# Loading two weights of a gated graph network in 32-row blocks and turning them on VectorE

## The chip, the core and the metric

The kernel runs on one core of one Trainium2 chip. The metric is device time in microseconds (us), the median of several executions. TensorE (PE) multiplies; VectorE (DVE), ScalarE (ACT) and GpSimd (POOL) work on tiles in on-chip memory; SyncE (SP) issues the transfers.

## What is computed

For each of 16 graphs, x has 512 nodes of 256 features. The state h starts as the rectified layer norm of x, three gated steps follow, and x is added at the end. Both adjacency matrices are the same `adj`.

```python
h = x                                      # x here: relu(layernorm(x))
for _ in range(3):
    a_in  = einsum('nm,bmd->bnd', in_mat, h)
    a_out = einsum('nm,bmd->bnd', out_mat, h)
    av = concatenate([a_in, a_out], axis=-1)
    z  = sigmoid(lin(av, w3_w, w3_b) + lin(h, u3_w, u3_b))
    r  = sigmoid(lin(av, w4_w, w4_b) + lin(h, u3_w, u3_b))
    hv = tanh(lin(av, w5_w, w5_b) + lin(r * h, u5_w, u5_b))
    h  = (1.0 - z) * h + z * hv
```

`lin(v, W, b)` is v times W transposed, plus b. w3, w4 and w5 are 256 x 512, u3 and u5 are 256 x 256. Since both halves of `av` are equal, the kernel adds the two halves of w3, w4 and w5 once.

## The kernel before

Graphs are taken in pairs (two sets, 0 and 1), eight pairs in all. A pair goes through six slots: j = 0, 1 are step one of set 0 and set 1, j = 2, 3 step two, and so on. Slots 0 and 1 of the first pair are written out ahead of the loop (`opening`; slot 0 of pair 0 is `first`), and each engine's program is written by hand in its own order. Engines wait for each other by semaphores.

All products are made of three float32r passes: each operand is split into a high part (`_hi`, made by ScalarE as a copy) and a low part (`_lo`, made by VectorE as source minus high part), and hi·hi, hi·lo and lo·hi are summed. Weights have to lie transposed (`wT_hi`, `wT_lo`) for TensorE. In a slot TensorE does, in order: `aggregate` (adj times h, 24 matmuls), `hidden_part` (u3), w4 for r, w3 for z, and w5 as the first half of the candidate; `candidate_end` (u5 on r·h) stands at the start of the next slot. u3, w4, w3, w5 and u5 take 12 matmuls each.

Before the first slot, adj and the weights are prepared. `prepare(i)` stands on three engines: TensorE turns a weight by four 128x128 transposes into a PSUM bank, ScalarE copies the bank to the high part, VectorE makes the low part. `PREP` lists what is prepared, u3 ahead of slot 0 and w4, w3, w5 and u5 in it, right behind the aggregate. GpSimd adds the two halves of w4, w3 and w5 (`sum_halves`) and then computes the inverse deviation of set 1, which VectorE needs to normalise set 1 (`normalise(0, 1)`).

VectorE in slot 0 makes the low parts of the aggregate and of w4, w3 and w5, adds up biases (`gate_bias`), normalises set 1 to `h_first`, turns it by 32x32 blocks to `f_blocks` (`turn_first`), makes u5's low part, then rh = r·h, its low part, the sum for z, and the low part `hn_lo` of set 1. SyncE loads x, adj and all weights first, then the biases, copies x to `x_out` (`keep_x`), and then waits for `f_blocks`, which it writes to DRAM (`f_bounce`) and reads back as `f_feats`, the features-by-nodes form of set 1. ScalarE reads `f_feats` at the start of slot 1.

Of the kernel before, what the change touches and what calls it, by code (L numbers as in the profile page):

```python
# [20 lines left out]
def gated_graph_network(nc, x, adj, w3_w, w3_b, u3_w, u3_b, w4_w, w4_b, w5_w, w5_b, u5_w, u5_b, out):  # L21
    B, N, D = x.shape
    M = N // P
    C = D // P
# [3 lines left out]
    with ctx:  # L28
# [3 lines left out]
        def sem(name):  # L32
            return ctx.enter_context(nc.semaphore(name))
# [60 lines left out]
        normed = sem("normed")  # L94
        half_mean, half_stats, half_eps, half_rstd = (sem(n) for n in ("half_mean", "half_stats", "half_eps", "half_rstd"))
        first_hi, first_lo = sem("first_hi"), sem("first_lo")
        first_kept = sem("first_kept")
        first_turned, last_turned = sem("first_turned"), sem("last_turned")
        blocks_turned, blocks_stored, nodes_landed = sem("blocks_turned"), sem("blocks_stored"), sem("nodes_landed")
        firsts_turned, firsts_stored, feats_landed = sem("firsts_turned"), sem("firsts_stored"), sem("feats_landed")  # L100
# [24 lines left out]
        out_v = out.rearrange("(g s) (p m) d -> g s p m d", s=SETS, m=M)  # L125


        PREP = [("adj", m) for m in range(M)] + [(n, 0) for n in ("u3", "w4", "w3", "w5", "u5")]
        PREP_BANK = [4, 5, 6, 7, 4, 6, 7, 0, 1]
        BANK_FREE = {M: 1, M + 1: 3, M + 2: 4}  # L130
        FIRST_KEPT = {M + 3: 1, M + 4: 2}
        WARMING = 23
        SUMMED = ["w4", "w3", "w5"]
        BIASES = [u3_b, w4_b, w3_b, w5_b, u5_b]
# [1 line left out]
        def prep_parts(i):  # L136
            name, m = PREP[i]
            if name == "adj":
                return adjT_hi[:, m, :], adjT_lo[:, m, :]
            return (wT_hi[name][:, :, :].rearrange("p c d -> p (c d)"),  # L140
                    wT_lo[name][:, :, :].rearrange("p c d -> p (c d)"))


        def unit(p, j, c=C - 1):

# [77 lines left out]
        def _(sp):  # L223
            def load_weight(name, w):
                sp.dma_start(w_rows[name][:, :, :], w.rearrange("(c p) i -> p c i", p=P)).then_inc(w_loaded[name], 16)

            def load_x(p, s):
                sp.dma_start(x_in[s][:, :, :], x_v[p, s]).then_inc(x_loaded[s], 16)

# [70 lines left out]
            load_weight("w4", w4_w)  # L300
            load_x(0, 1)
            load_weight("w3", w3_w)
            load_weight("w5", w5_w)
            load_weight("u5", u5_w)
            for i, b in enumerate(BIASES):
                sp.dma_start(bias_cols[:, i, :], b.rearrange("(c p) -> p c", p=P),
                             allow_slow_non_contiguous=True).then_inc(bias_loaded, 16)
            for s in range(SETS):
                keep_x(0, s)
            pairs(sp, slot)  # L310
# [17 lines left out]
        @block.gpsimd  # L328
        def _(pool):
            pool.memset(ident[:, :], 0.0).then_inc(ident_zero, 1)  # L330
            pool.memset(minus_half[:, :], -0.5).then_inc(half_ready, 1)  # L331
            pool.wait_ge(ident_zero, 1)
            pool.affine_select(out=ident[:, :], in_=ident[:, :], compare_op=ALU.not_equal, fill=1.0, base=0,  # L333
                               pattern=[[-1, P]], channel_multiplier=1).then_inc(ident_ready, 1)
            pool.memset(minus_ident[:, :], 0.0).then_inc(minus_zero, 1)
            pool.wait_ge(minus_zero, 1)
            pool.affine_select(out=minus_ident[:, :], in_=minus_ident[:, :], compare_op=ALU.not_equal, fill=-1.0, base=0,
                               pattern=[[-1, P]], channel_multiplier=1).then_inc(minus_ready, 1)
            pool.wait_ge(half_ready, 1)

            def inverse_deviation(p, s):
                pool.wait_ge(eps_added, once(p, s))
                pool.tensor_tensor(rstd[s][:, :], var_eps[:, :], minus_half[:, :], ALU.pow).then_inc(rstd_ready, 1)

            def sum_halves(name):
                pool.wait_ge(w_loaded[name], 16)
                pool.tensor_tensor(w_rows[name][:, :, 0:D], w_rows[name][:, :, 0:D], w_rows[name][:, :, D:2 * D],
                                   ALU.add).then_inc(rows_summed, 1)

            pool.wait_ge(half_eps, 1)  # L350
            pool.tensor_tensor(rstd[0][:, 0:2], var_eps[:, 0:2], minus_half[:, 0:2], ALU.pow).then_inc(half_rstd, 1)
            pool.wait_ge(eps_added, 1)
            pool.tensor_tensor(rstd[0][:, 2:4], var_eps[:, 2:4], minus_half[:, 2:4], ALU.pow).then_inc(rstd_ready, 1)
            pool.wait_ge(first_lo, 2)
            sum_halves("w4")
            sum_halves("w3")
            sum_halves("w5")
            inverse_deviation(0, 1)
            with pool.Fori(0, PAIRS - 1) as p:
                for s in range(SETS):  # L360
                    inverse_deviation(p + 1, s)
# [3 lines left out]
        def _(pe):  # L365
# [52 lines left out]
            def prepare(i):  # L418
                name, m = PREP[i]
                dst = bank[PREP_BANK[i]]  # L420
                if name == "adj":
                    if m == 0:
                        pe.wait_ge(adj_loaded, 16)

                    cols = adj_rows[:, :, :].rearrange("q k (p m) -> q k m p", m=M)
                    for k in range(M):
                        last = pe.transpose(dst[:, k * P:(k + 1) * P], cols[:, k, m, :], ident[:, :])  # L427
                else:
                    if name in SUMMED:
                        pe.wait_ge(rows_summed, SUMMED.index(name) + 1)  # L430
                    else:
                        pe.wait_ge(w_loaded[name], 16)
                    if i in FIRST_KEPT:
                        pe.wait_ge(first_kept, FIRST_KEPT[i])
                    else:
                        pe.wait_ge(prep_hi, BANK_FREE[i])
                        pe.wait_ge(prep_lo, BANK_FREE[i])
                    for i_c in range(C):
                        for o_c in range(C):
                            last = pe.transpose(dst[:, i_c * D + o_c * P:i_c * D + (o_c + 1) * P],  # L440
                                                w_rows[name][:, o_c, i_c * P:(i_c + 1) * P], ident[:, :])
                last.then_inc(prep_turned, 1)
# [59 lines left out]
            def weights_split(i):  # L502
                pe.wait_ge(prep_hi, i + 1)
                pe.wait_ge(prep_lo, i + 1)
# [16 lines left out]
            def slot(p, j, opening, last):  # L521
# [17 lines left out]
                for c in range(C):  # L539
                    linear("w3", agg_z[c], c, a_hi, a_lo).then_inc(z_done, 1)  # L540
                if first:
                    weights_split(M + 4)
                else:
                    pe.wait_ge(cand_ready, unit(*before(p, j)))
                if last and j == UNITS - 1:
# [26 lines left out]
        def _(act):  # L572
# [5 lines left out]
            def relu(dst, src):  # L578
                return act.activation(dst, src, ACT.Relu)
# [16 lines left out]
            def keep_first_turned():  # L596

                for c in range(C):
                    act.wait_ge(hf0_lo_ready, c + 1)
                    relu(hf[0][:, c, :], turned[c][:, :]).then_inc(first_kept, 1)  # L600

            def take_first_half(p, s, c):
                relu(by_quarters(hf[s], c), feats_of(c))
# [8 lines left out]
            def take_hidden(p, j):  # L612
                s = j % SETS
                act.wait_ge(nodes_landed, HOP * hop_count(p, j - SETS))
                for t in range(2):
                    copy(by_blocks(hn_hi[s], t), nodes_by_chunk(t)).then_inc(hn_hi_ready, 1)

            def prepare(i):
                act.wait_ge(prep_turned, i + 1)
# [2 lines left out]
            def slot(p, j, opening, last):  # L622
# [17 lines left out]
                    act.wait_ge(agg_done, unit(p, j, c))  # L640
                    copy(a_hi[:, c, :], agg_z[c][:, :]).then_inc(a_hi_ready, 1)
                if first:
                    for i in range(M + 1, M + 4):
                        prepare(i)
                for c in range(C):
                    act.wait_ge(u_done, unit(p, j, c))
                    copy(u_kept[:, c, :], u_r[c][:, :]).then_inc(u_copied, 1)
                if first:
                    act.wait_ge(bias_ready, 3)
                for c in range(C):  # L650
                    act.wait_ge(r_done, unit(p, j, c))
                    act.activation(r_buf[:, c, :], u_r[c][:, :], ACT.Sigmoid,  # L652
                                   bias=gate_bias[:, 0, c:c + 1]).then_inc(r_ready, 1)
                if first:
                    prepare(M + 4)
                for c in range(C):
                    act.wait_ge(rh_ready, unit(p, j, c))
                    copy(rh_hi[:, c, :], rh[:, c, :]).then_inc(rh_hi_ready, 1)
# [46 lines left out]
        def _(dve):  # L705
# [95 lines left out]
            def take_hidden(p, j):  # L801
                s = j % SETS
                for t in range(2):
                    dve.wait_ge(hn_hi_ready, later(p, j, t))
                    low(by_blocks(hn_lo[s], t), nodes_by_chunk(t), by_blocks(hn_hi[s], t)).then_inc(hn_lo_ready, 1)

            def add_x(p, s):

                dve.wait_ge(x_copied[s], 16 * (p + 1))
                dve.sem_inc(dve_passed, 1)  # L810
                dve.wait_ge(nodes_landed, HOP * hop_count(p, UNITS - SETS + s))
                for t in range(2):
                    dve.tensor_tensor(by_blocks(x_out[s], t), nodes_by_chunk(t), by_blocks(x_out[s], t),
                                      ALU.add).then_inc(out_summed, 1)
# [41 lines left out]
            def slot(p, j, opening, last):  # L856
# [19 lines left out]
                if first or not opening:  # L876
                    split_aggregate(p, j)
                if first:
                    for i in range(M + 1, M + 4):
                        prepare(i)  # L880
                    dve.wait_ge(bias_loaded, 16 * len(BIASES))
                    for g, (b0, b1) in enumerate(((1, 0), (2, 0), (3, 4))):
                        dve.tensor_tensor(gate_bias[:, g, :], bias_cols[:, b0, :], bias_cols[:, b1, :],
                                          ALU.add).then_inc(bias_ready, 1)
                    normalise(0, 1)
                    turn_first(0, 1, fresh=True)
                if not last and j >= UNITS - SETS:
# [2 lines left out]
                if not last and j in (UNITS - SETS - 1, UNITS - SETS):  # L890
                    statistics(p + 1, j - (UNITS - SETS - 1))
                if first:
                    prepare(M + 4)
                for c in range(C):
                    dve.wait_ge(r_ready, unit(p, j, c))
                    dve.tensor_tensor(rh[:, c, :], r_buf[:, c, :], hf[s][:, c, :], ALU.mult).then_inc(rh_ready, 1)  # L896
# [68 lines left out]
```

## Time and profile before

| what | value |
|---|---|
| median of 3 runs | 933.48 us (933.38 to 933.53) |
| the profiled execution's own time | 933.35 us |
| its span | 931.6 us |
| TensorE busy | 926.9 us (100%), 4139 matmuls and transposes |
| VectorE busy | 704.4 us (76%) |
| ScalarE busy | 493.0 us (53%) |
| GpSimd busy | 24.2 us (3%) |
| granted TensorE clock | 1.000 |

The span is the time from the first to the last instruction on the core; the run's own time is 1.75 us longer, which lies around it. Matmuls are pipelined, so their durations overlap and the spacing of their starts is what a stretch of them costs. A wait shows as idle time of the engine just before an instruction, with what released it.

### The profile page before, as it was taken

The page shows a single profiled execution, that of the slowest core. Times are in us where ns is not written, and L with a number is a line of the kernel's source. Part 1 is how long each engine was busy: PE and PEld are TensorE (multiplying, and loading weights), DVE is VectorE, ACT ScalarE, POOL GpSimd, SP SyncE. Part 2 cuts the span into 40 slices and gives each one's busy share as a digit, 9 for nine tenths or more (in the row PEclk, how much of TensorE's full clock was granted, in tenths as well). Part 3 has the DMA queues.
Part 4 walks back from the last instruction along what each step waited for, and adds up shares of the span by engine and source line. Part 5 has one row for each costly group of instructions (what it writes and reads, how often), then busy time and mean ns, then how long its engine had stood idle before and what let it go on. Part 6 is the DMA issues. An engine that isn't in the chain of part 4 may idle for free.

```text
span 931.6 us, 12030 instructions
## 1 busy us (share of the span) xinstructions
PE 926.9 (100%) x4139; PEld 769.9 (83%) x4139; DVE 704.4 (76%) x1245; ACT 493.0 (53%) x814; POOL 24.2 (3%) x29
## 2 busy tenths in 40 slices
PE   9999999999999999999999999999999999999998
PEld 8888888888888888888888888888888888888887
DVE  7778877678777787778877688766887579875765
ACT  5655455555654455555554455555554555555543
POOL 3000000000000000000000000000000000000000
PEclk9999999999999999999999999999999999999999
DMA  6221332213322233232232313323233222332112
GB/s 233 84 91 52 124 142 91 90 68 133 115 90 100 78 115 113 90 113 89 91 135 80 122 72 105 130 76 112 90 113 128 75 90 90 125 123 67 46 46 91
DMA packets 55519, 93.55 MB, mean 100 GB/s; under 512 B 7248, under 2 KB 40528, under 8 KB 55376
## 3 DMA queue, kind: packets, MB, share of 16 engines
q1 hardware_dynamic: 55504, 93.35, 28.0%
q8 instruction: 9, 0.15, 0.1%
q14 instruction: 6, 0.05, 0.0%
HBM read 44.05 MB, written 40.89 MB: 91 GB/s over the span
## 4 chain that ended last, share of the span: by engine, by line
PE 100%; POOL 0%; DVE 0%; issue 0%; POOLq 0%
PE bank L370 98%; PE bank L468 1%; PE bank L554 1%; PE bank L427 0%; PE bank L440 0%; PE bank L383 0%; PE bank L392 0%; PE bank L414 0%; PE bank L406 0%; PE bank L401 0%; DVE x_out L832 0%; POOL ident L333 0%; POOL ident L330 0%; POOLq L333 0%; POOL minus_half L331 0%
## 5 line engine op out<-in xcount | busy, mean ns | idle before, releaser
L896 DVE TENSOR_TENSOR rh<-r_buf,hf 128x512 f32<-128x512 f32 x96 | 65.6, 691 | 131.7 <-ACT r_buf L652 131.7
L370 PE MATMUL bank<-adjT_hi,hn_hi 128*128 128x512 f32 x376 | 146.3, 389 | 0.0
L370 PE MATMUL bank<-adjT_lo,hn_hi 128*128 128x512 f32 x376 | 146.3, 389 | 0.0
L370 PE MATMUL bank<-adjT_hi,hn_lo 128*128 128x512 f32 x376 | 146.3, 389 | 0.0
L676 ACT ACTIVATE cand<-bank,gate_bias 128x512 f32<-128x512 f32 x94 | 64.9, 690 | 97.8 <-PE bank L370 97.8
L576 ACT ACTIVATE a_hi<-bank 128x512 fp32r<-128x512 f32 x96 | 56.7, 592 | 110.9 <-PE bank L370 108.7
L652 ACT ACTIVATE r_buf<-bank,gate_bias 128x512 f32<-128x512 f32 x96 | 66.2, 690 | 68.7 <-PE bank L370 68.7
L711 DVE TENSOR_TENSOR a_lo<-bank,a_hi 128x512 fp32r<-128x512 f32 x96 | 65.5, 683 | 43.9 <-ACT a_hi L576 43.9
L576 ACT ACTIVATE u_kept<-bank 128x512 f32<-128x512 f32 x96 | 57.4, 598 | 73.2 <-PE bank L370 73.2
L839 DVE TENSOR_TENSOR cand<-z_buf,cand 128x512 f32<-128x512 f32 x94 | 62.9, 670 | 26.8 <-ACT cand L676 26.7
L370 PEld LDWEIGHTS bank<-adjT_lo,hn_hi 128*128 128x128 f32 x376 | 70.6, 188 | 14.7
L370 PEld LDWEIGHTS bank<-adjT_hi,hn_lo 128*128 128x128 f32 x376 | 70.6, 188 | 14.7
L370 PEld LDWEIGHTS bank<-adjT_hi,hn_hi 128*128 128x128 f32 x376 | 70.6, 188 | 14.6
L370 PE MATMUL bank<-a_hi,w5T_lo 128*128 128x512 f32 (+1 forms) x196 | 75.4, 385 | 0.0
L370 PE MATMUL bank<-rh_hi,u5T_hi 128*128 128x512 f32 (+1 forms) x196 | 75.4, 385 | 0.0
L370 PE MATMUL bank<-rh_lo,u5T_hi 128*128 128x512 f32 (+1 forms) x196 | 75.4, 385 | 0.0
L370 PE MATMUL bank<-a_lo,w5T_hi 128*128 128x512 f32 (+1 forms) x196 | 75.4, 385 | 0.0
L370 PE MATMUL bank<-rh_hi,u5T_lo 128*128 128x512 f32 (+1 forms) x196 | 75.4, 385 | 0.0
L370 PE MATMUL bank<-a_hi,w5T_hi 128*128 128x512 f32 (+1 forms) x196 | 75.4, 385 | 0.0
L370 PE MATMUL bank<-hf_hi,u3T_hi 128*128 128x512 f32 x192 | 74.8, 389 | 0.0
L370 PE MATMUL bank<-hf_lo,u3T_hi 128*128 128x512 f32 x192 | 74.7, 389 | 0.0
L370 PE MATMUL bank<-hf_hi,u3T_lo 128*128 128x512 f32 x192 | 74.7, 389 | 0.0
(115 smaller groups left out, 1869.9 us busy)
## 6 DMA issues: line engine op xcount, KB each, us to landing
h_bounce<-h_blocks SPq DMA_DIRECT2D x47, 512.0 KB, 2.6
h_nodes<-h_bounce SPq DMA_DIRECT2D x188, 128.0 KB, 2.8
x_in<-in_x SPq DMA_DIRECT2D x16, 512.0 KB, 4.4
x_out<-x_in SPq DMA_DIRECT2D x16, 512.0 KB, 2.8
f_bounce<-f_blocks SPq DMA_DIRECT2D x15, 512.0 KB, 2.6
f_feats<-f_bounce SPq DMA_DIRECT2D x60, 128.0 KB, 2.8
out<-x_out SPq DMA_DIRECT2D x14, 512.0 KB, 2.7
w_rows<-in_L_gnn_w_w SPq DMA_DIRECT2D x3, 512.0 KB, 8.1
```

The source lines that it names most:

```text
L370: last = pe.matmul(dst[:, :], w, m, start=start and i == 0, stop=stop and i == len(passes) - 1, skip_group_check=onto)
L468: done = pe.matmul(agg_z[c][:, :], hn[0][:, m, c * P:(c + 1) * P], adjT[:, m, :], start=m == 0 and hn is hn_hi and adjT is adjT_hi, stop=last)
L554: pe.transpose(turned[0][:, 0:P], ident[:, :], ident[:, :])
L576: return act.activation(dst, src, ACT.Copy)
L652: act.activation(r_buf[:, c, :], u_r[c][:, :], ACT.Sigmoid, bias=gate_bias[:, 0, c:c + 1]).then_inc(r_ready, 1)
L676: act.activation(cand[:, c, :], cand_ps[c][:, :], ACT.Tanh, bias=gate_bias[:, 2, c:c + 1]).then_inc(cand_ready, 1)
L711: return dve.tensor_tensor(dst, src, f32(hi), ALU.subtract)
L839: dve.tensor_tensor(cand[:, c, :], z_buf[:, c, :], cand[:, c, :], ALU.mult).then_inc(zc_ready, 1)
L896: dve.tensor_tensor(rh[:, c, :], r_buf[:, c, :], hf[s][:, c, :], ALU.mult).then_inc(rh_ready, 1)
```

## The change

w5 and u5 leave `PREP`. SyncE issues the biases earlier, and then fetches w5 in 16 and u5 in 8 transfers. Each takes 32 partitions; in a partition it puts 8 runs of 32 elements, and it places the 32x32 blocks of the weight where they belong in the transposed matrix, so that what is left to do is to turn every 32x32 block in place. VectorE does that with one block transpose for each weight (`turn_weight`), into `cand`, a tile that is free until the end of slot 0. ScalarE and VectorE split from there (`split_blocks`). TensorE waits for both weights' parts before its first use of w5. The semaphore `first_kept`, for which TensorE's w5 and u5 transposes waited, is gone.

```diff
-        PREP = [("adj", m) for m in range(M)] + [(n, 0) for n in ("u3", "w4", "w3", "w5", "u5")]
-        PREP_BANK = [4, 5, 6, 7, 4, 6, 7, 0, 1]
+        PREP = [("adj", m) for m in range(M)] + [(n, 0) for n in ("u3", "w4", "w3")]
+        PREP_BANK = [4, 5, 6, 7, 4, 6, 7]
         BANK_FREE = {M: 1, M + 1: 3, M + 2: 4}
-        FIRST_KEPT = {M + 3: 1, M + 4: 2}
+        BY_BLOCKS = ["w5", "u5"]
...
+            def load_by_blocks(name, w, halves):
+
+                blocks = w.rearrange("(b o) (h c q i) -> h c q o b i", o=32, h=halves, c=C, i=32)
+                for h in range(halves):
+                    for c in range(C):
+                        for q in range(4):
+                            part = w_rows[name][32 * q:32 * q + 32, c, h * D:(h + 1) * D]
+                            sp.dma_start(part.rearrange("p (b i) -> p b i", i=32),
+                                         blocks[h, c, q]).then_inc(w_loaded[name], 16)
...
             load_weight("w3", w3_w)
-            load_weight("w5", w5_w)
-            load_weight("u5", u5_w)
             for i, b in enumerate(BIASES):
                 sp.dma_start(bias_cols[:, i, :], b.rearrange("(c p) -> p c", p=P),
                              allow_slow_non_contiguous=True).then_inc(bias_loaded, 16)
+            load_by_blocks("w5", w5_w, 2)
+            load_by_blocks("u5", u5_w, 1)
             for s in range(SETS):
                 keep_x(0, s)
...
             def sum_halves(name):
-                pool.wait_ge(w_loaded[name], 16)
+                pool.wait_ge(w_loaded[name], 16 * (2 * 4 * C if name in BY_BLOCKS else 1))
...
                 if first:
-                    weights_split(M + 4)
+                    pe.wait_ge(blocks_hi, len(BY_BLOCKS))
+                    pe.wait_ge(blocks_lo, len(BY_BLOCKS))
...
+            def split_blocks(name):
+                src, hi, lo = block_parts(name)
+                act.wait_ge(weight_turned, BY_BLOCKS.index(name) + 1)
+                copy(hi, src).then_inc(blocks_hi, 1)
...
+            def turn_weight(name):
+
+                if name in SUMMED:
+                    dve.wait_ge(rows_summed, SUMMED.index(name) + 1)
+                else:
+                    dve.wait_ge(w_loaded[name], 16 * 4 * C)
+                dve.transpose(block_parts(name)[0].rearrange("p (c b i) -> p c b i", c=C, i=32),
+                              w_rows[name][:, :, 0:D].rearrange("p c (b i) -> p c b i", i=32)).then_inc(weight_turned, 1)
+
+            def split_blocks(name):
+                src, hi, lo = block_parts(name)
+                dve.wait_ge(blocks_hi, BY_BLOCKS.index(name) + 1)
+                low(lo, src, hi).then_inc(blocks_lo, 1)
...
                         dve.tensor_tensor(gate_bias[:, g, :], bias_cols[:, b0, :], bias_cols[:, b1, :],
                                           ALU.add).then_inc(bias_ready, 1)
+                    for name in BY_BLOCKS:
+                        turn_weight(name)
                     normalise(0, 1)
                     turn_first(0, 1, fresh=True)
...
                 if first:
-                    prepare(M + 4)
+                    for name in BY_BLOCKS:
+                        split_blocks(name)
```

This is VectorE's order in slot 0 before, from the low part of w3 on; the waits are semaphores.

```order
L711 TENSOR_TENSOR w3T_lo<-bank,w3T_hi 128x512 [waits prep_hi]
L711 TENSOR_TENSOR w5T_lo<-bank,w5T_hi 128x512 [waits prep_hi]
L883 TENSOR_TENSOR gate_bias<-bias_cols 128x2 [waits bias_loaded]
L883 TENSOR_TENSOR gate_bias<-bias_cols 128x2 x2
L761 TENSOR_SCALAR h_first<-x_in,mean_var,rstd 128x256 [waits rstd_ready]
L761 TENSOR_SCALAR h_first<-x_in,mean_var,rstd 128x256 x3
L780 STREAM_TRANSPOSE f_blocks<-h_first 128x2x2x4x32 [waits normed] x2
L711 TENSOR_TENSOR u5T_lo<-bank,u5T_hi 128x512 [waits prep_hi]
L896 TENSOR_TENSOR rh<-r_buf,hf 128x512 [waits r_ready] x2
```

The same place in VectorE's program of the changed kernel:

```order
L730 TENSOR_TENSOR w3T_lo<-bank,w3T_hi 128x512 [waits prep_hi]
L916 TENSOR_TENSOR gate_bias<-bias_cols 128x2 [waits bias_loaded]
L916 TENSOR_TENSOR gate_bias<-bias_cols 128x2 x2
L832 STREAM_TRANSPOSE cand<-w_rows 128x512 [waits rows_summed]
L832 STREAM_TRANSPOSE cand<-u_rows 128x512 [waits u5_loaded]
L780 TENSOR_SCALAR h_first<-x_in,mean_var,rstd 128x256 [waits rstd_ready]
L780 TENSOR_SCALAR h_first<-x_in,mean_var,rstd 128x256 x3
L799 STREAM_TRANSPOSE f_blocks<-h_first 128x2x2x4x32 [waits normed] x2
L730 TENSOR_TENSOR w5T_lo<-cand,w5T_hi 128x512 [waits blocks_hi]
L730 TENSOR_TENSOR u5T_lo<-cand,u5T_hi 128x512 [waits blocks_hi]
L932 TENSOR_TENSOR rh<-r_buf,hf 128x512 [waits r_ready] x2
```

Two block transposes now stand ahead of the normalising of set 1, the second waiting for u5's transfers, and both low parts stand together behind `f_blocks`.

SyncE's first issues of the changed kernel, up to the writing of `f_blocks` (`u_rows` and `w_rows` are the weights as loaded):

```order
L243 DMA x_in<-in_x 128x1024
L313 DMA adj_rows<-in_adj 128x2048
L230 DMA u_rows<-in_L_gnn_u_w 128x2x256
L230 DMA w_rows<-in_L_gnn_w_w 128x2x512
L243 DMA x_in<-in_x 128x1024
L230 DMA w_rows<-in_L_gnn_w_w 128x2x512
L319 DMA bias_cols<-in_L_gnn_u_b 128x2x1
L319 DMA bias_cols<-in_L_gnn_w_b 128x2x1 x3
L319 DMA bias_cols<-in_L_gnn_u_b 128x2x1
L239 DMA w_rows<-in_L_gnn_w_w 32x8x32 x16
L239 DMA u_rows<-in_L_gnn_u_w 32x8x32 x8
```

Where w5 and u5 stood as two issues ahead of the five biases, 24 issues now stand behind them, and `x_out` and `f_bounce` come after these.

## Rows read from the trace of the kernel before

**Rows 1.** The chain that ended last, in order: start us, us, what.
```profile
1.53 5.17 PE bank L554 x23
...
10.29 5.50 PE bank L468 x24
15.79 1.75 PE bank L440 x16
17.53 908.81 PE bank L370 x4032
```

**Rows 2.** Instructions in time: start us, us; TensorE's first weight load for w5.
```profile
25.32 0.19 PEld L370 LDWEIGHTS bank<-a_hi,w5T_hi 128*128 128x128 f32 x1
```

**Rows 3.** SyncE's issues in order of time, from w4 on (nine of thirteen).
```profile
2.15 0.47 SPq L225 DMA_DIRECT2D w_rows<-in_L_gnn_w_w  x1
...
4.38 0.51 SPq L225 DMA_DIRECT2D u_rows<-in_L_gnn_u_w  x1
4.94 0.48 SPq L306 DMA_DIRECT2D bias_cols<-in_L_gnn_u_b  x1
5.46 1.72 SPq L306 DMA_DIRECT2D bias_cols<-in_L_gnn_w_b  x1
7.22 1.29 SPq L306 DMA_DIRECT2D bias_cols<-in_L_gnn_w_b  x1
8.55 1.15 SPq L306 DMA_DIRECT2D bias_cols<-in_L_gnn_w_b  x1
9.74 0.59 SPq L306 DMA_DIRECT2D bias_cols<-in_L_gnn_u_b  x1
10.37 1.32 SPq L233 DMA_DIRECT2D x_out<-x_in  x2
```

**Rows 4.** SyncE's issues at 22 to 27 us.
```profile
22.12 0.34 SPq L270 DMA_DIRECT2D f_bounce<-f_blocks  x1
24.88 1.76 SPq L277 DMA_DIRECT2D f_feats<-f_bounce  x4
```

**Rows 5.** DMA queue from 12.5 to 13.3 us, then from 26 to 28.2 us.
```profile
DMA packets 1075, 0.10 MB, mean 129 GB/s; under 512 B 987, under 2 KB 1072, under 8 KB 1075
q1 hardware_dynamic: 1075, 0.10, 102.8%
...
DMA packets 560, 0.51 MB, mean 232 GB/s; under 512 B 62, under 2 KB 560, under 8 KB 560
q1 hardware_dynamic: 560, 0.51, 73.2%
```

**Rows 6.** VectorE in order of time, 17.4 to 27.5 us.
```profile
17.43 0.68 DVE L711 TENSOR_TENSOR w4T_lo<-bank,w4T_hi 128x512 fp32r<-128x512 f32 x1
...
19.43 1.37 DVE L761 TENSOR_SCALAR h_first<-x_in,mean_var,rstd 128x256 f32<-128x256 f32 x4
20.73 1.30 DVE L780 STREAM_TRANSPOSE f_blocks<-h_first 128x512 f32<-128x512 f32 x2
24.23 0.69 DVE L711 TENSOR_TENSOR u5T_lo<-bank,u5T_hi 128x512 fp32r<-128x512 f32 x1 [2.21 <-ACT u5T_hi L576]
24.84 1.28 DVE L896 TENSOR_TENSOR rh<-r_buf,hf 128x512 f32<-128x512 f32 x2
26.22 1.29 DVE L711 TENSOR_TENSOR rh_lo<-rh,rh_hi 128x512 fp32r<-128x512 f32 x2
```

**Rows 7.** Transfers of h_nodes, 188 of them: issue to landing.
```profile
L263 SPq DMA_DIRECT2D h_nodes<-h_bounce x188: 303/429/644, 42.1 to 914.6; - x188
...
DMA to landing us min/median/max: 2.4/2.8/4.1
```

**Rows 8.** GpSimd in order of time, from 10 us on.
```profile
10.40 3.81 POOL L347 TENSOR_TENSOR w_rows<-w_rows 128x512 f32<-128x512 f32 x3 [3.25 <-DVE hn_lo L715]
15.44 1.02 POOL L343 TENSOR_TENSOR rstd<-var_eps,minus_half 128x4 f32<-128x4 f32 x1 [1.22 <-DVE var_eps L728]
```

**Rows 9.** ScalarE in order of time, around its first reading of f_feats.
```profile
29.83 0.69 ACT L676 ACTIVATE cand<-bank,gate_bias 128x512 f32<-128x512 f32 x1 [0.33 <-PE bank L370]
30.41 0.62 ACT L579 ACTIVATE hf<-f_feats 128x512 f32<-128x512 f32 x1
```

More of the change, by code:

```diff
@@ L96, in gated_graph_network @@
         first_hi, first_lo = sem("first_hi"), sem("first_lo")
-        first_kept = sem("first_kept")
+        blocks_hi, blocks_lo, weight_turned = sem("blocks_hi"), sem("blocks_lo"), sem("weight_turned")
         first_turned, last_turned = sem("first_turned"), sem("last_turned")
@@ L141, in prep_parts, with block_parts @@
                     wT_lo[name][:, :, :].rearrange("p c d -> p (c d)"))
+        def block_parts(n):
+            return (cand[:, BY_BLOCKS.index(n), :], wT_hi[n][:, :, :].rearrange("p c d -> p (c d)"),
+                    wT_lo[n][:, :, :].rearrange("p c d -> p (c d)"))
         def unit(p, j, c=C - 1):
@@ L432, in prepare @@
                         pe.wait_ge(w_loaded[name], 16)
[L433 to L437, printed above, removed]
+                    pe.wait_ge(prep_hi, BANK_FREE[i])
+                    pe.wait_ge(prep_lo, BANK_FREE[i])
                     for i_c in range(C):
@@ L599, in keep_first_turned @@
                     act.wait_ge(hf0_lo_ready, c + 1)
-                    relu(hf[0][:, c, :], turned[c][:, :]).then_inc(first_kept, 1)
+                    relu(hf[0][:, c, :], turned[c][:, :])
             def take_first_half(p, s, c):
@@ L642, in slot @@
                 if first:
-                    for i in range(M + 1, M + 4):
+                    for i in range(M + 1, len(PREP)):
                         prepare(i)
@@ L649, in slot @@
                     act.wait_ge(bias_ready, 3)
+                if first:
+                    for name in BY_BLOCKS:
+                        split_blocks(name)
                 for c in range(C):
@@ L653, in slot @@
                                    bias=gate_bias[:, 0, c:c + 1]).then_inc(r_ready, 1)
-                if first:
-                    prepare(M + 4)
                 for c in range(C):
@@ L878, in slot @@
                 if first:
-                    for i in range(M + 1, M + 4):
+                    for i in range(M + 1, len(PREP)):
                         prepare(i)
@@ L892, in slot @@
                 if first:
-                    prepare(M + 4)
+                    for name in BY_BLOCKS:
+                        split_blocks(name)
                 for c in range(C):
```

## The prediction, made before the change was timed

> **What bounds the kernel now.** I read the chain that ended last first. From 1.53 us to its last half microsecond it runs on TensorE alone: 23 warming transposes, the preparation, and then 4032 matmuls of one line in 908.81 us, 0.225 us each [rows 1]. In that stretch no wait stands in the chain, so TensorE is the bound, and an edit changes the time in two ways only: by instructions taken off TensorE, and by a wait put before one of them. The change lies in the first 30 us. There I read SyncE's issues, the DMA queue, and then VectorE and GpSimd in order of time, since they feed TensorE's first use of w5.
>
> **What is removed.** Eight of the 16 transposes of 128x128 in the second preparation stretch (four for w5, four for u5). The 16 took 1.75 us [rows 1], 0.109 us each, so 0.87 us goes. TensorE then reaches its first use of w5 0.87 us sooner: the weight load for it, with all before it unstalled, began at 25.32 us [rows 2], and would begin at 24.45. What lies between has room: the low part of w4 was split by 18.1 us [rows 6], and w4 is used 24 matmuls ahead of w5, some 5.4 us. Nothing else can be gained: minus 0.87 us is the floor of the whole change.
>
> **What is added: transfers.** w5 comes in 16 transfers of 32 partitions with 8 runs of 128 bytes each, u5 in 8 more. That is 256 packets a transfer and, over 16 DMA engines, 16 packets for each engine, as a whole weight (256 rows) or a bias (256 elements) made before. When do they issue? SyncE issued steadily up to the first bias; the second, third and fourth then took 1.72, 1.29 and 1.15 us each [rows 3], although all have the form of the first, which took 0.48. I read this as a queue that takes only so many packets ahead: issues go on when older ones drain. In the new order two weights are gone from ahead of the biases, and the first two block transfers stand where the last two biases stood, with as many packets ahead of them. So the second block transfer should end its issue where the fifth bias did, at 10.33 us. By then w3 has drained and the biases are next; they drain fast, so the other 22 are limited by issue or by their own packets.
>
> *Issue.* Four short transfers went out in 1.76 us, 0.44 each [rows 4]; the six from w4 to the first bias went from 2.15 to 5.42 us, 0.54 each [rows 3]. Between these I take 0.50: 22 x 0.50 = 11.0 us, so issue ends at 21.3 and the last starts at about 20.85.
>
> *Packets.* 128 bytes do not occur in the trace. Nearest below are the biases: from 12.5 to 13.3 us 1075 packets took 102.8% of 16 engines, 13.2 us of engine time; with the 88 larger ones at the price below this leaves 9 ns for one of 4 bytes [rows 5]. Nearest above are the 1 KB pieces: from 26 to 28.2 us 498 of them (560 less 62 tiny ones) took 25.8 us, 52 ns each [rows 5]. A straight line between gives 14 ns at 128 bytes, so a transfer of 16 packets an engine takes 0.23 us (bounds 0.14 and 0.83). I take 0.23, since 128 is near the lower end; issue at 0.50 is then the limit.
>
> The Trainium skill, DMA: Bandwidth & Descriptors, section Rules for kernel authors, warns that transfers under 64 KB pay mostly overhead, and these are 32 KB. Its table under Bandwidth, Measured, has 0.68 us for 4 KB and 0.95 us for 64 KB; by an estimate of 0.8 us from it, 24 transfers would take 19 us and not 12. The rows of this trace bear on it only with the bounds above.
>
> *Landing.* The fastest of the 188 like transfers, DRAM to 32 partitions, took 2.4 us from issue to landing, the median 2.8 [rows 7]. With little queued I take 2.4: u5 has landed at 23.25 us, w5 (its last issue starts near 16.8) at 19.2.
>
> **What is added: the chain behind them.** GpSimd's sum for w5 takes 1.27 us (three in 3.81) and was done at 14.2; now it ends near 20.5. The inverse deviation of set 1 stands behind it on GpSimd and moves from 15.44 to about 20.5, done by 21.5 [rows 8]. VectorE is the trouble. It turns w5 (near 20.5 to 21.2), and then waits in order for u5. Behind that wait stand the normalising of set 1, its block transposes, and only then the two low splits that TensorE waits for before it uses w5. The deviation at 21.5 is hidden by the wait for u5 at 23.25; without that cover it would itself start the normalising at 21.5.
>
> From u5's landing: start at 23.3; turning u5 0.65 (a block transpose of 128x512, half of the pair's 1.30); normalising 1.30 (19.43 to 20.73); the two block transposes 1.30; two low splits 1.29, as the pair rh_lo [rows 6]. That ends at 27.84 us. With 0.1 us to TensorE the weight load starts at 27.95 instead of 25.32: **plus 2.6 us**, a wait of 3.5 us of which 0.87 is the removed work. ScalarE's two high splits end by about 24.6 and are hidden; they push r's sigmoid back to about 26, ahead of rh.
>
> Does it grow afterwards? rh started 0.61 us after the u5 split started and rh_lo ended at 27.51 [rows 6], so from the end of the splits rh_lo needs 2.6 us; TensorE's 12 w5 matmuls give 12 x 0.227 = 2.7. It just fits. z and hn_lo add 2.4 us while TensorE does another 2.7: fits. The features of set 1 leave by way of SyncE when f_blocks is done, now at 26.5 instead of 22.03, 4.5 us later; the last f_feats issue began 0.44 before 26.64, landed by [rows 7] near 28.6, and ScalarE read them at 30.41 [rows 4, 9]: a slack of 1.8. All moves by 2.6, so the features are 1.9 later against it: the slack is just used up. No second wait, or a tenth or two, and ScalarE's next results have more room than that before TensorE. The x_out copies move back 11 us; their first reader is slots away. The loop is unchanged.
>
> Sum: 933.35 (the profiled run, span 931.6) + 2.6 = 935.95; the median of the three runs is 0.13 higher, so 936.1.
>
> **The rivals.**
> *Covered (not slower).* The forecast hangs on issue pace: with 0.44 a transfer the issue ends at 20.0, u5 lands at 22.0, and the net is +1.3; 934.8. Below 22.5 us for the landing the change is within 0.2% (1.87 us, about what a measurement of this kernel can tell from none), and below 20.6 the wait is gone and 932.6 stands. For it: f_feats went at 0.44. Against: every issue of 16 packets an engine took 0.43 to 0.59, plus 0.04 between.
> *Packets bind.* At 52 ns, 0.83 us a transfer, 24 from about 11.2 us end at 31.1; plus a landing tail of some 0.7 this is 31.8, 8.5 later: +11, 944.6. For it: short runs read from DRAM are not in the trace. Against: 4-byte ones drained at 9 ns.
> *The clock falls in the wait.* The warming transposes took 5.17 us, 0.225 each, right after TensorE had stood still for 1.53 us; the later ones took 0.109 [rows 1]. That is the ratio of 1.2 to 2.4 GHz, though the granted clock is printed as 1.00. If 3.5 us of idleness brings that back, with as long a slow stretch, half of 5.17 is lost: +2.6 more, 938.7. Against: nothing later in the trace shows an idle TensorE, so nothing shows it either way.
> The Trainium skill, TensorE: Matmul & The Clock Gate, section Why this matters for your kernels, advises against idle gaps between bursts of matmuls since the clock drops to half; the start in [rows 1] fits it, no wait in this trace tests it.
> *It does not do what it says.* If the eight transposes were hidden there would be no 0.87 to gain; the chain has them on it.
>
> **How the numbers follow.** Forecast, +1.9 to +4.8 without a change of clock: 0.47. Clock falls: 0.17. Packets bind, above +4.8: 0.11. Within 0.2%: 0.24 (0.05 of it with the wait gone altogether). Faster by over 0.2% is out of reach of 0.87 us: 0.01 for what I do not see. Slower is 0.47 + 0.17 + 0.11 = 0.75. The likeliest is 936.1, its own range 935.4 to 938.3. The 8-in-10 range goes from 934.4 (leaving out the lower part of the covered case, 0.1) to 941 (leaving out 0.1 at the top).
>
> **What would show it.** Right: eight preparation transposes for weights in that stretch instead of 16; a TensorE wait of 3 to 4 us on w5T_lo, and none later; 24 block issues about 0.5 us apart, the last starting near 21 us; VectorE idle up to 23 us and again none until the splits; matmul spacing 0.227 after the wait. Wrong: a spacing near 0.45 after it (clock); issue times above 0.8 us (packets bind); no wait (covered); or a second wait on hn_lo, rh_lo or the features.

## The result, and the profile after

| kernel | median us | lowest to highest | executions |
|---|---|---|---|
| before | 933.43 | 933.37 to 933.62 | 6 |
| changed | 938.59 | 938.01 to 939.72 | 6 |

The ratio is 1.0057, with a 95% interval from 1.0046 to 1.0067: the change makes the kernel slower by 5.16 us. The profiled execution of the changed kernel took 939.72 us, the longest of its six, with a span of 937.9 us and a mean granted clock of 0.996. So the sums below are made against 939.72 - 933.35 = 6.37 us.

The chain that ended last of the changed kernel (start us, us, what), beside [rows 1]:

```profile
21.65 0.45 SPq L239
...
22.14 0.45 SPq L239
...
22.63 2.10 DMA u_rows<-in_L_gnn_u_w
...
24.76 0.71 DVE cand L832
25.47 1.26 DVE h_first L780 x4
26.73 1.21 DVE f_blocks L799 x2
27.95 0.57 DVE w5T_lo L730
28.52 0.61 DVE u5T_lo L730
29.13 0.14 issue
29.27 903.40 PE bank L385 x3996
```

Before, the chain lay on TensorE from 1.53 us on. Now it lies on SyncE's issues until 22.63, on the last transfer of u5, and on five items of VectorE's program (nine instructions), one behind the other, before TensorE takes over. Behind 29.27 TensorE waits no more: in the whole profile its waits are these two (us in total, times, longest us), of which the second is the start of the kernel, as before.

```profile
PE bank L385 <- DVE u5T_lo L730: 4.4, 1, 4.4
PE bank L567 <- POOL ident L348: 1.5, 1, 1.5
```

TensorE's matmuls around the wait, in time (start us, us), and its granted clock in the stretches ahead of, in and behind it (us, busy, clock, DMA share, GB/s):

```profile
24.52 0.39 PE L385 MATMUL bank<-a_hi,w3T_lo 128*128 128x512 f32 x1
29.27 0.77 PE L385 MATMUL bank<-a_hi,w5T_hi 128*128 128x512 f32 x1 [4.35 <-DVE u5T_lo L730]
29.83 0.63 PE L385 MATMUL bank<-a_lo,w5T_hi 128*128 128x512 f32 x1
30.25 0.63 PE L385 MATMUL bank<-a_hi,w5T_lo 128*128 128x512 f32 x1
...
34.52 0.42 PE L385 MATMUL bank<-rh_hi,u5T_hi 128*128 128x512 f32 x1
34.78 0.40 PE L385 MATMUL bank<-rh_lo,u5T_hi 128*128 128x512 f32 x1
```

```profile
20.00:24.90 4.90, 4.90 (x22) 1.00 0.49 109
24.90:29.20 4.30, 0.01 (x1) 0.83 0.53 216
29.20:34.50 5.30, 5.24 (x12) 0.50 0.52 174
34.50:40.00 5.50, 5.50 (x25) 0.99 0.00 0
```

In the kernel before, the first w5 matmul stood here:

```profile
25.55 0.39 PE L370 MATMUL bank<-a_hi,w5T_hi 128*128 128x512 f32 x1
```

It now begins 3.72 us later. Then the 12 matmuls of w5 take 5.25 us (29.27 to 34.52), where at 0.227 apart they took 2.72: 2.53 us more, at a granted clock of 0.50, which is 1.2 GHz instead of 2.4. 3.72 + 2.53 = 6.25 of the 6.37 us. The loop behind it has its 0.227 spacing again.

### The profile page after: what moved, and what is told of

The parts are those of the page before. It is cut to its first block, busy times and chain, and to the rows that moved or that the text cites. A ratio compares the mean times of both kernels' runs of the same rounds, so it can differ in the third digit from the quotient of the medians.

```text
span 937.9 us, 12036 instructions
## 1 busy us (share of the span) xinstructions
PE 928.9 (99%) x4131; PEld 770.7 (82%) x4131; DVE 705.8 (75%) x1247; ACT 493.3 (53%) x814; POOL 24.3 (3%) x29
## 4 chain that ended last, share of the span: by engine, by line
PE 97%; SPq 2%; DVE 1%; DMA 0%; issue 0%
PE bank L385 96%; SPq L239 1%; SPq L319 0%; DMA u_rows<-in_L_gnn_u_w 0%; SPq L230 0%; DVE h_first L780 0%; DVE f_blocks L799 0%; SPq L243 0%; DVE cand L832 0%; PE bank L407 0%; DVE u5T_lo L730 0%; PE bank L429 0%; DVE w5T_lo L730 0%; PE bank L421 0%; PE bank L416 0%
```

## The experiments

Each was timed beside the kernel before, whose median was 933.46 to 933.50 us on the three occasions; experiment 6 has one execution.

**1. Keep TensorE busy in the wait.**

```diff
                 if first:
+                    for _ in range(36):
+                        pe.transpose(cand_ps[0][:, 0:P], ident[:, :], ident[:, :])
                     pe.wait_ge(blocks_hi, len(BY_BLOCKS))
```

> The changed kernel with 36 more transposes of the identity on TensorE (about 36 x 0.109 = 3.9 us) put just ahead of its wait for w5 and u5, so that TensorE is idle for well under a microsecond. Theory (the wait costs 3.7 us, and a slower clock behind it 2.5 us more): the wait's end stays where it is, near 29.2 us, the w5 matmuls come 0.227 us apart instead of 0.427, and the time falls by about 2.4 us, to 936.2. Rival (the 0.427 spacing comes from the operands, e.g. from VectorE and ScalarE working on the same tiles, not from the idle time): spacing and time stay, 938.6.

Measured: 936.49 us (936.45 to 936.60, 6 executions), ratio 1.0032 (1.0020 to 1.0045).

```profile
24.70 4.09 PE L555 MATMUL bank<-ident 128*128 128x128 f32 x36
28.55 0.48 PE L385 MATMUL bank<-a_hi,w5T_hi 128*128 128x512 f32 x1
28.86 0.40 PE L385 MATMUL bank<-a_lo,w5T_hi 128*128 128x512 f32 x1
29.10 0.40 PE L385 MATMUL bank<-a_hi,w5T_lo 128*128 128x512 f32 x1
```

With the same operands and the same neighbours the w5 matmuls are 0.23 apart again and the time is 2.1 us lower; 28.55 - 25.55 = 3.00 is what is left of the loss, and the time says 3.01. The granted clock was 1.00 through the 36 transposes and behind them. So the slow spacing comes from TensorE having had nothing to do, and useless work in the wait makes the kernel faster. In this profile w5's matmuls could also start 0.7 us earlier than in the first one; experiments 5 and 6 return to that.

**2. The same programs, the weights in two plain transfers.**

```diff
-            load_by_blocks("w5", w5_w, 2)
-            load_by_blocks("u5", u5_w, 1)
+            load_weight("w5", w5_w)
+            load_weight("u5", u5_w)
```

(and the counts waited for set to one transfer each)

> The changed kernel, but w5 and u5 come in one contiguous transfer each at the place of the 24, with VectorE's and ScalarE's programs unchanged; the placing of the 32x32 blocks is left out, so w5 and u5 are not the right matrices. Theory (the late landing of the block transfers is the whole cost; the longer program on VectorE is free): no TensorE wait, time 933.43 - 0.87 = 932.6. Rival (VectorE's two more block transposes and the low splits placed together already make TensorE wait): a wait of 1 us or more on w5T_lo or u5T_lo stays, time 933.5 or more.

Measured: 932.60 us (932.41 to 932.76, 10), ratio 0.9991 (0.9981 to 1.0000; the interval just reaches 1). TensorE has no wait behind the first 8 us. VectorE's rows are those of the changed kernel, from the block transposes on:

```profile
18.77 0.70 DVE L832 STREAM_TRANSPOSE cand<-w_rows 128x512 f32<-128x512 f32 x1
19.39 0.67 DVE L832 STREAM_TRANSPOSE cand<-u_rows 128x512 f32<-128x512 f32 x1
19.99 1.34 DVE L780 TENSOR_SCALAR h_first<-x_in,mean_var,rstd 128x256 f32<-128x256 f32 x4
21.24 1.30 DVE L799 STREAM_TRANSPOSE f_blocks<-h_first 128x512 f32<-128x512 f32 x2
22.46 0.65 DVE L730 TENSOR_TENSOR w5T_lo<-cand,w5T_hi 128x512 fp32r<-128x512 f32 x1
23.04 0.68 DVE L730 TENSOR_TENSOR u5T_lo<-cand,u5T_hi 128x512 fp32r<-128x512 f32 x1
```

Everything is split by 23.7, ahead of the 24.45 at which TensorE asks. The longer program on VectorE costs nothing by itself; the eight transposes are worth 0.88 us (0.87 forecast); the whole loss comes with the 24 transfers and with what has to wait for them.

**3. Issues or packets: 48 half transfers.**

```diff
-                            sp.dma_start(part.rearrange("p (b i) -> p b i", i=32),
-                                         blocks[h, c, q]).then_inc(w_loaded[name], 16)
+                            for b in (0, 4):
+                                sp.dma_start(part.rearrange("p (b i) -> p b i", i=32)[:, b:b + 4, :],
+                                             blocks[h, c, q][:, b:b + 4, :]).then_inc(w_loaded[name], 16)
```

(and the counts waited for doubled)

> The changed kernel with each block transfer cut in two (4 runs of 128 bytes a partition instead of 8): 48 transfers, the same packets and bytes. Theory (SyncE's issue pace of 0.495 us is the limit, a packet of 128 bytes costs an engine about 12.5 ns): 24 more issues, the last landing about 11.9 us later than 24.76, TensorE's wait longer by as much, time about 950. Rival (packets or bytes are the limit): the last landing moves by under 2 us, time under 941.

Measured: 948.63 us (948.17 to 949.22, 4), ratio 1.0163 (1.0146 to 1.0180). SyncE's block issues of this kernel in time:

```profile
8.45 16.33 SPq L240 DMA_DIRECT2D w_rows<-in_L_gnn_w_w  x32
24.82 7.55 SPq L240 DMA_DIRECT2D u_rows<-in_L_gnn_u_w  x16
```

u5 landed at 33.93 us, 9.2 later than in the first profile where 11.9 had been expected, and TensorE waited 13.47 us instead of 4.35. The last 16 issues are 0.475 us apart with half the packets each, where they were 0.495 apart with all of them (about 1 us over 48); the long issue (below) was 0.6 us shorter, and the second and third block issues, 0.68 and 1.31 us in the changed kernel, were 0.43 each here. The direction was right and the size too large: the time is 10.0 us above the changed kernel's, where 11.9 was expected. The pace of issue is the limit. The queue was not: in the changed kernel from 12 to 14.5 us, when issues were at full pace, it shows

```profile
DMA packets 1719, 0.21 MB, mean 83 GB/s; under 512 B 1719, under 2 KB 1719, under 8 KB 1719
q1 hardware_dynamic: 1719, 0.21, 53.6%
```

53.6% of 16 engines for 2.5 us, 21.4 us over 1719 packets: 12.5 ns each (the forecast's line gave 14).

**4. One part alone: only u5 by blocks.** w5 stays whole and on TensorE.

```diff
-        PREP = [("adj", m) for m in range(M)] + [(n, 0) for n in ("u3", "w4", "w3")]
-        PREP_BANK = [4, 5, 6, 7, 4, 6, 7]
+        PREP = [("adj", m) for m in range(M)] + [(n, 0) for n in ("u3", "w4", "w3", "w5")]
+        PREP_BANK = [4, 5, 6, 7, 4, 6, 7, 0]
...
-        BY_BLOCKS = ["w5", "u5"]
+        FIRST_KEPT = {M + 3: 1}
+        BY_BLOCKS = ["u5"]
```

> One part alone: only u5 comes in 8 block transfers and is turned by VectorE; w5 is loaded whole and turned by TensorE as before. Theory: the 8 issues start near 10 us and end near 14.5, u5 lands by 17, before VectorE comes to it at 19.5; no wait, and four transposes fewer: 933.43 - 0.44 = 933.0. Rival (turning ahead of the normalising delays set 1 and costs a wait in the next slot): a wait on hn_lo or the features, 933.5 to 934.5.

Measured: 933.03 us (932.88 to 933.37, 10), ratio 0.9995 (0.9986 to 1.0005). SyncE's eight issues lay between 9.63 and 14.75 us, and TensorE had no wait in slot 0 or 1. Set 1's `f_blocks` came 0.66 us later than before (22.69 for 22.03), and no wait followed from it.

**5 and 6. The long issue.** In the first profile the eleventh block issue took 2.04 us, all others from the fourth on 0.45:

```profile
14.13 0.45 SPq L239
...
14.63 2.04 SPq L239
...
16.71 0.45 SPq L239
```

I ran the changed kernel again, and with a dozen counter instructions on SyncE ahead of the blocks:

```diff
+            for _ in range(12):
+                sp.sem_inc(sp_passed, 1)
             load_by_blocks("w5", w5_w, 2)
```

> The changed kernel itself once more. What is asked: whether one issue among SyncE's 24 is long again (2.04 us at 14.63 in the first profile), and how long the slow matmul spacing lasts. Theory (both belong to the kernel): a long issue ending near 16.3 to 16.7 us, 10 to 14 matmuls at 0.427, time 938.0 to 939.7. Rival (the long issue was an accident of that run): 24 issues at the same pace, the wait 0.8 to 1.5 us shorter.

> The changed kernel with 12 more counter instructions on SyncE ahead of the first block transfer, to find what the long issue belongs to. Theory A (it is SyncE's own program being fetched, reached at a fixed instruction): the long issue comes several transfers earlier than the 12th, by time near 10 to 12 us. Theory B (it belongs to the time or to what another engine does, as the fetch on queue 8 near 14.8 us): it stays near 14.6 to 16.5 us, on whatever transfer stands there. Theory C (it belongs to the number of transfers issued): it stays on the 11th or 12th block transfer.

Measured: again 938.53 us (937.60 and 939.47, ratio 1.0055, 1.0036 to 1.0073), a long issue of 1.88 us at 14.55. With the counter instructions 939.17 us in one execution. Its long issue:

```profile
15.23 1.43 SPq L239 DMA_DIRECT2D w_rows<-in_L_gnn_w_w  x1
```

This was its 12th block. In the run with 36 transposes it was the 12th, at 15.10 us and 1.16 long, in the run with 48 transfers the 14th, at 14.84 and 1.40. So it belongs neither to a fixed place in SyncE's program nor to a count of transfers. In all eight profiles whose block issues reach that far it starts at 14.5 to 15.4 us and ends at 16.2 to 17.1. The time alone is not the cause either: in experiments 4 and 10 two `x_out` issues stand from 14.79 to 15.96 and from 14.92 to 16.08 us, and they take 0.53 and 0.59 us, as in the changed kernel at 23 us. One packet on the queue named instruction goes with it: it runs at 14.8 us in the changed kernel, inside the long issue, and inside it or within 0.2 us of its start in the other seven; in experiments 4 and 10 it runs at 16.5 and 15.9 us, when no issue follows for 6 us. This is what a fetch of program that holds up the next issue would look like, but no run moved that packet by itself, so the cause stays open. What the long issue costs is clear: 0.7 to 1.6 us of issue time.

**7. Half the filler.** 18 transposes instead of 36 in the edit of experiment 1.

> As the run with 36 transposes before the wait, with 18 (some 2.0 us), so that TensorE is idle for about 2.2 us instead of 4.4 or 0. Theory (the slow spacing comes when the idle time is long enough, and costs 2.4 us or nothing): the time is near 936.4 if 2.2 us are too short, near 938.6 if not; I expect 936.4 in most executions. Rival (the loss is in proportion to the idle time): about half of it, 937.5.

Measured: 936.40 us (935.92 to 936.55, 6), ratio 1.0032 (1.0020 to 1.0044), clock 1.00 in all six. Its profile has TensorE idle for 1.15 us ahead of w5 (24.76 + 2.13 to 28.04; less than the 2.2 I had reckoned, since the long issue was 1.18 us in this run and the transfers landed earlier) and the 0.23 spacing after it. Half the filler gives back as much as all of it; the loss is not in proportion. The other end says the same: in experiment 3, behind an idle time of 13.47 us, the 12 matmuls of w5 took 4.91 us (38.47 to 43.38), no more than the 5.25 behind 4.35.

**8. A version meant to beat both.** ScalarE issues u5's blocks in its idle first microseconds, SyncE only w5's; GpSimd computes the deviation ahead of w5's sum; VectorE turns u5 first and w5 behind `f_blocks`; ScalarE makes both high parts behind r. Shown is ScalarE's part:

```diff
             act.activation(warm[:, :], minus_half[:, 0:1], ACT.Sigmoid)
+            blocks = u5_w.rearrange("(b o) (c q i) -> c q o b i", o=32, c=C, i=32)
+            for c in range(C):
+                for q in range(4):
+                    act.dma_start(w_rows["u5"][32 * q:32 * q + 32, c, :].rearrange("p (b i) -> p b i", i=32),
+                                  blocks[c, q]).then_inc(w_loaded["u5"], 16)
```

> A version meant to beat both: u5's 8 block transfers are issued by ScalarE in its idle time before 7 us, SyncE issues only w5's 16; GpSimd computes set 1's deviation before w5's sum; VectorE turns u5 first and w5 behind f_blocks; ScalarE splits behind r. Theory: w5 lands near 20.7, is turned by 22.9, its low part is ready at 24.1, just ahead of TensorE's 24.45: no wait, 933.43 - 0.87 = 932.6. Rival (ScalarE's transfers take DMA time from adj, which TensorE's first transposes wait for, or w5 lands a microsecond later): +0.3 to +1.5 on that, 932.9 to 934.1.

Measured: 933.29 us (933.10 to 933.57, 11), ratio 0.9999 (0.9990 to 1.0008). No difference from the kernel before is shown, and the rival is what happened, in both its halves. The chain of this kernel at the start, its wait for adj (us in total, times, longest us), and the two hardware queues from 2 to 7 us, of which q10 is ScalarE's:

```profile
1.21 6.11 DMA adj_rows<-in_adj
7.32 0.04 issue
7.37 1.23 PE bank L441 x8
```

```profile
PE bank L441 <- DMA adj_rows<-in_adj: 1.4, 1, 1.4
```

```profile
q1 hardware_dynamic: 378, 1.64, 85.9%
q10 hardware_dynamic: 438, 0.05, 7.0%
```

adj lands 6.11 us after its issue began, and TensorE's first transposes of it start at 7.37. In all other profiles adj took 5.3 to 5.7 us and its transposes had begun by 6.94 (6.70 before); several of them have a shorter wait for adj too, so it is the later landing that counts, not the wait as such. ScalarE's issues are the only part of the edit that acts before 7 us, and SyncE's queue moved 1.64 MB in that stretch where it moved 1.85 before. Then w5's low part is only ready at 25.28, which costs 0.18 more: the first w5 matmul starts at 25.43, 0.82 later than the 24.61 of experiment 2. So nearly all of the 0.87 us that the eight transposes gave is lost again.

**9. What stands behind the wait on VectorE.**

```diff
-            sum_halves("w5")
             inverse_deviation(0, 1)
+            sum_halves("w5")
...
-                    for name in BY_BLOCKS:
-                        turn_weight(name)
                     normalise(0, 1)
                     turn_first(0, 1, fresh=True)
+                    for name in BY_BLOCKS:
+                        turn_weight(name)
```

> The changed kernel in another order: GpSimd computes set 1's deviation before w5's sum, and VectorE normalises set 1 and turns it to f_blocks before it waits for w5 and u5, so that only u5's turning and the two low splits stand behind u5's landing. Theory (what stands behind the wait on VectorE counts in full): f_blocks at 21.6 us, u5 landed at 24 to 24.8, turned 0.65 later, its high part 0.6 and its low part 0.65 behind, TensorE's weight load near 26.8 instead of 29.1; an idle time of some 2.3 us, by the run with 18 transposes too short for the slow spacing; time 933.43 + 26.8 - 25.3 = 934.9. Rival (the wait is set by the transfers and ScalarE's high splits, whatever VectorE does before): over 936.

Measured: 934.48 us (934.00 to 936.69, 10), ratio 1.0015 (1.0006 to 1.0024).

```profile
24.19 0.71 DVE L832 STREAM_TRANSPOSE cand<-u_rows 128x512 f32<-128x512 f32 x1 [2.10 <-DMA u_rows<-in_L_gnn_u_w]
24.82 0.65 DVE L730 TENSOR_TENSOR w5T_lo<-cand,w5T_hi 128x512 fp32r<-128x512 f32 x1
25.60 0.69 DVE L730 TENSOR_TENSOR u5T_lo<-cand,u5T_hi 128x512 fp32r<-128x512 f32 x1
```

```profile
26.43 0.47 PE L385 MATMUL bank<-a_hi,w5T_hi 128*128 128x512 f32 x1 [1.62 <-DVE u5T_lo L730]
```

The same transfers, the same work, another order on two engines: 4.2 of the 5.16 us are gone. The wait ends at 26.43 where 26.8 was expected. Profile against profile it is 5.43 us (939.72 and 934.29): 2.84 from the wait's end (29.27 to 26.43), of which 2.47 are the normalising and the turning of set 1 that no longer stand behind u5's landing and 0.57 an earlier landing, less 0.2 for u5's high part, which VectorE now waits for; and 2.53 from the clock, which by its mean no longer falls in eight of ten executions. In the two slowest (936.11 and 936.69) the mean clock was 0.998 as in the changed kernel's faster ones, but neither has a profile, so how long TensorE was idle in them is not known. The expectation took 2.3 us of idle time for too short by experiment 7; that experiment's profile had only 1.15, so its reason did not hold, and 1.62 us is what this profile had.

**10. u5 alone, more executions.**

> u5 alone by blocks, once more and with more rounds, as the version that may beat both. Theory: no wait, four transposes of 0.109 us fewer than before: 933.0, 0.44 below the kernel before. Rival: no difference beyond the scatter.

Measured: 933.01 us (932.90 to 933.45, 11), ratio 0.9995 (0.9986 to 1.0004). The interval of the ratio takes in 1, but the medians of experiments 4 and 10, which are one kernel, agree (0.45 and 0.49 below before, 0.44 forecast). It is the fastest version of this study that computes the right result; the difference is a twentieth of a per cent, and it is not shown beyond the scatter.

## Why the prediction held, and where it missed

The direction and the range held; the likeliest case was not the one that came. I forecast +2.6 at an unchanged clock, 0.47, and gave the falling clock 0.17. It is the falling clock that happened, in all six executions (mean clock 0.996 to 0.998, where before it was 1.000). The rival's own figure, 938.7, is close to the 938.59 measured, and that is partly luck: in the profiled execution, 939.72, the wait also ended 1.1 us later than forecast, and the median execution has no profile that would show how its loss is divided.

**Removed work.** 0.87 us forecast, 0.88 by experiment 2. Right.

**Where the transfers start.** Forecast: as many packets ahead of the first block transfers as ahead of the last two biases, so the second block ends where the fifth bias did, at 10.33. The reading of the queue held: in both kernels the first issue held up is SyncE's tenth, the second bias before (1.72 us at 5.46 [rows 3]) and the fourth bias after (1.90 us at 5.50). The second block ended at 9.78 and the third at 11.13. Forecast for the third: 10.83. Right to 0.3 us.

**Pace of issue.** 0.50 taken, 0.495 measured. **Packets** 14 ns taken, 12.5 measured; the rival in which packets bind is refuted by experiment 3. The prediction's estimate of 0.8 us for a 32 KB transfer, from the table in the Trainium skill, DMA: Bandwidth & Descriptors, section Bandwidth, Measured (for transfers over 128 partitions issued by GpSimd), is not borne out either: the transfers went out every 0.495 us, and 16 packets an engine at 12.5 ns are 0.2 us.

**The end of the issues** missed: 21.3 forecast, 23.08 measured (22.63 + 0.45). 1.6 of the 1.8 us are the one long issue, which no row of before could show, since SyncE had nothing to issue from 11.7 us to 22.1. **Landing** 2.4 taken, 2.10 measured.

**The chain on VectorE.** 4.54 us from u5's turning to the last split forecast, 29.13 - 24.76 = 4.37 measured; experiment 9 takes its middle out and the time follows. The first w5 matmul came at 29.27, 1.1 us later than the 28.18 that the forecast amounts to: issue +1.8, landing -0.3, chain -0.2, and the hand-over.

**The clock** is the term that decided, and the step that failed: the sum put it at nothing behind a wait of 3.5 us, and it measured 2.53. [rows 1] had the price, 5.17 us of transposes at double spacing behind an idle start; I carried it into a rival as +2.6, but I let it weigh little because no other wait in the trace tested it. That the rows at the start are the slow clock, though it is printed as 1.00 there, is borne out by experiment 1, where the same transposes were 0.107 us apart. That the price agreed to a tenth is in part luck: the same 23 transposes took from 4.11 to 5.17 us in the profiles of this study. The Trainium skill, TensorE: Matmul & The Clock Gate, section Why this matters for your kernels, advises against such gaps; the trace after agrees, with 0.50 granted from 29.2 to 34.5 us.

**Afterwards.** No second wait was forecast. The profile has none. At half clock TensorE left the other engines more room than I had reckoned, so this was not tested at the forecast's own tightness there; in experiment 1 at full clock it was, and there was none either.

**The covered rival** had a slip in it. With u5 landed at 20.6 us the net would be nothing, but by the forecast's own chain (4.54 us, and 0.1 to TensorE) TensorE would still wait, from 24.45 to about 25.3; the wait is gone only below 19.8. No run that had both weights by SyncE's block transfers landed u5 that early, so it changes no measured figure, only the share of that rival.

## What to carry to other kernels

A transfer cut into many costs SyncE about half a microsecond a piece, with 128 packets or with 256; count the issues, not the bytes, and follow the last one through everything that stands in line behind its wait. When a sum leaves TensorE idle where it was not before, price the clock with it, from the stretch in the same profile where the engine starts from rest, and consider harmless transposes in the gap. Before giving up such an edit, move on the waiting engine whatever does not need the late data ahead of the wait: here that gave back four fifths of the loss, clock included.

## What the runs showed of the hardware that I had not expected

Transposes of the identity hold the clock as matmuls do: 36 of them in 3.85 us kept it at 1.00. With 18 transposes and 1.15 us of idle time in the profile it fell in none of six executions. With the order of experiment 9, 1.62 us in its profile, the mean clock was lower in 2 of 10. With the changed kernel, 4.35 and 3.92 us in its two profiles, and with experiment 3, 13.47 us, it was lower in every one (8 of 8 and 4 of 4). Since the two executions of experiment 9 have no profile, this does not show whether the idle time alone decides. The changed kernel's scatter, 938.01 to 939.72, goes with the mean clock: three executions with 0.998 took 938.0 to 938.3, three with 0.996 took 938.9 to 939.7. Slow stretches of different lengths would do that, but all profiled executions of this kernel were at 0.996, so it is not shown.

ScalarE's eight issues ahead of 6 us put only 438 packets, 0.05 MB, through between 2 and 7 us, and still TensorE's start on adj came 0.67 us later. And in every profile whose block issues reach 15 us, one of them is 0.7 to 1.6 us longer than its like; its cause is open.
